# Two copies on ScalarE and two projections on TensorE, each one slot later in a software pipeline

### Which function is being tuned?

```python
# layer 0, xt = x as (B, 1024, 256)
qkv = (xt @ Wp.T + bp).reshape(B, -1, 4, 192)
q, k, v = jnp.split(qkv, 3, axis=-1)
attn = softmax(einsum('bihd,bjhd->bijh', q, k) * 64**-0.5, axis=2)
x = einsum('bijh,bjhd->bihd', attn, v).reshape(B, -1, 256) @ Wo.T + bo + xt
# layer 1, x as (B, 256, 1024)
h = group_norm(x, norm_w, norm_b)            # 8 groups of 32 channels
q, k, v = split(einsum('oc,bcn->bon', qkv_w, h), 3, axis=1)
attn = softmax(einsum('bcn,bcm->bnm', q, k) * 256**-0.5)
x = x + einsum('oc,bcn->bon', proj_w, einsum('bnm,bcm->bcn', attn, v)) + proj_b
```

### What does the change do?

In the body pass alone, `h0` and `h1` move from the task lists of slots 19 and 20 to those of slots 20 and 21. Since ScalarE and GpSimd both walk these lists, the copies and the subtractions move on both. The operations `m0` and `m1` stay on VectorE where they were. The fillers `g0` and `g1` move from slots 22 and 23 to 23 and 24, on TensorE, ScalarE and VectorE. Waits are worked out from the lists, so each names the same operations as before. Prologue and last pass are untouched.

```diff
     BODY: (0, None,
-        {..., 18: "Q1", 19: "K1", 22: "g0", 23: "g1", 26: "va", 30: "vb"},
+        {..., 18: "Q1", 19: "K1", 23: "g0", 24: "g1", 26: "va", 30: "vb"},
         {17: "G1", 19: "G2"},
-        {..., 18: ["s1"], 19: ["m0", "h0"], 20: ["m1", "h1"], 34: ["y0"], ...}),
+        {..., 18: ["s1"], 19: ["m0"], 20: ["m1", "h0"], 21: ["h1"], 34: ["y0"], ...}),
```

More of the change, by code:

```diff
@@ L77 @@
     BODY: (0, None,
-        {0: "K0", 1: "Q0", 7: "Va", 9: "Vb", 15: "W0", 16: "W1", 18: "Q1", 19: "K1", 22: "g0", 23: "g1", 26: "va", 30: "vb"},
+        {0: "K0", 1: "Q0", 7: "Va", 9: "Vb", 15: "W0", 16: "W1", 18: "Q1", 19: "K1", 23: "g0", 24: "g1", 26: "va", 30: "vb"},
         {17: "G1", 19: "G2"},
-        {9: ["O1a"], 13: ["O1b"], 15: ["VS"], 17: ["s0"], 18: ["s1"], 19: ["m0", "h0"], 20: ["m1", "h1"], 34: ["y0"], 37: ["y1"], 38: ["O0"]}),
+        {9: ["O1a"], 13: ["O1b"], 15: ["VS"], 17: ["s0"], 18: ["s1"], 19: ["m0"], 20: ["m1", "h0"], 21: ["h1"], 34: ["y0"], 37: ["y1"], 38: ["O0"]}),
     LAST: (0, (12, 14),
```

### Where does the old version spend its time?

How to read it: one execution, slowest core, us unless ns; L and a number is a source line. 1 busy time by engine, 2 the same in 40 slices (tenths; PEclk the granted TensorE clock), 3 DMA queues, 4 the chain that set the end, 5 groups by cost and what they waited for, 6 DMA issues and landing times.

```text
span 2983.0 us, 48869 instructions
## 1 busy us (share of the span) xinstructions
PE 2817.7 (94%) x15460; PEld 2365.7 (79%) x15460; DVE 2004.4 (67%) x3128; ACT 1806.7 (61%) x3146; POOL 1467.3 (49%) x825
## 2 busy tenths in 40 slices
PE   6899999999999999999999999999999999999978
PEld 5778787787887888878888877878778888788867
DVE  3776766767667576675866757676675766757653
ACT  3775665656657475665756657566575665657552
POOL 2654545554455454554545545454554545545432
PEclk9999999999999999999999999999999999999999
DMA  3220212102121011211202112021210212102000
GB/s 96 52 59 15 55 40 69 40 15 54 40 69 40 23 50 37 69 40 34 56 26 62 40 51 58 15 55 40 69 40 16 54 40 69 40 27 57 17 29 15
DMA packets 45931, 131.80 MB, mean 44 GB/s; under 512 B 8752, under 2 KB 10800, under 8 KB 45616
## 3 DMA queue, kind: packets, MB, share of 16 engines
q1 hardware_dynamic: 45616, 127.96, 16.4%
HBM read 35.66 MB, written 16.78 MB: 18 GB/s over the span
## 4 chain that ended last, share of the span: by engine, by line
issue 45%; POOL 37%; PE 13%; DVE 2%; DMA 1%; ACT 1%; POOLq 1%; SPq 1%; DVEq 0%; ACTq 0%
POOL probs L998 34%; PE ring L468 7%; PE tbank L618 2%; PE acc L468 2%; POOL chan_lo L1018 2%; POOL og_lo L1018 1%; PE acc L652 1%; PE acc L650 1%; DVE negmax L949 1%; POOLq L997 1%; DVE pt_lo L844 0%; DMA k_ll<-k_ll 0%; POOL rstd L1007 0%; DMA q_st<-o_f 0%; ACT pt_hi L689 0%
## 5 line engine op out<-in xcount | busy, mean ns | idle before, releaser
L998 POOL TENSOR_TENSOR probs<-probs,rden 128x1024 f32<-128x1024 f32 x640 | 1219.2, 1906 | 1264.0 <-DVE rden L955 1263.1
L689 ACT ACTIVATE pt_hi<-tbank 128x512 fp32r<-128x512 f32 x1280 | 699.0, 596 | 733.0 <-PE tbank L618 729.7
L844 DVE TENSOR_TENSOR pt_lo<-tbank,pt_hi 128x512 fp32r<-128x512 f32 x1280 | 819.6, 682 | 323.9 <-ACT pt_hi L689 318.4
L949 DVE TENSOR_REDUCE negmax<-ring 128x1 f32<-128x1024 f32 x640 | 778.7, 1217 | 143.9 <-PE ring L468 122.2
L697 ACT ACTIVATE probs<-ring,negmax 128x1024 f32<-128x1024 f32 x640 | 717.3, 1121 | 99.5 <-DVE negmax L949 90.6
L618 PE MATMUL tbank<-ident,probs 128*128 128x128 f32 x5120 | 682.5, 275 | 75.0 <-DVE pt_lo L844 43.8
L618 PEld LDWEIGHTS tbank<-ident,probs 128*128 128x128 f32 x5120 | 593.4, 142 | 192.7 <-DVE pt_lo L844 100.8
L468 PE MATMUL ring<-k_hh,q_st 128*128 128x512 f32 x1024 | 435.1, 425 | 37.3 <-ACT probs L697 32.6
L468 PE MATMUL ring<-k_ll,q_st 128*128 128x512 f32 x1024 | 403.6, 394 | 0.0
L652 PE MATMUL acc<-pt_lo,v_st 128*128 128x512 f32 x1024 | 402.5, 393 | 0.0
L650 PE MATMUL acc<-pt_hi,v_st 128*128 128x512 f32 x1024 | 400.5, 391 | 0.0
(11 more groups left out here) (104 smaller groups left out, 3493.6 us busy)
## 6 DMA issues: line engine op xcount, KB each, us to landing
k_hh<-k_hh SPq DMA_DIRECT2D x96, 256.0 KB, 2.9
k_ll<-k_ll SPq DMA_DIRECT2D x96, 256.0 KB, 4.3
resid<-in_x_dram SPq DMA_DIRECT2D x32, 512.0 KB, 4.2
out_dram<-resid SPq DMA_DIRECT2D x64, 256.0 KB, 2.1
x_stage<-in_x_dram SPq DMA_DIRECT2D x31, 512.0 KB, 3.3
q_st<-q_st SPq DMA_DIRECT2D x32, 256.0 KB, 3.6
q_st<-o_f SPq DMA_DIRECT2D x32, 256.0 KB, 3.8
q_st<-x_stage SPq DMA_DIRECT2D x32, 256.0 KB, 3.3
```

What stands on the lines that cost most here:

```text
L689: return nc.scalar.activation(dst, src, ACT.Identity, **kw)
L844: return nc.vector.tensor_tensor(dst, src, hi.bitcast(F32), ALU.subtract)
L949: nc.vector.tensor_reduce(negmax[:, b:b + 1], ring[ring_of(at, tile)][:, :], axis=AX.X, op=ALU.max, negate=True).then_inc(max_done, 1)
L998: pool.tensor_tensor(probs[:, b, :], probs[:, b, :], rden[:, b:b + 1].to_broadcast([P, HW]), ALU.mult).then_inc(norm_done, 1)
```

### How fast was the old version?

| what | value |
| --- | --- |
| median of three runs | 2986.86 us (2986.54 to 2992.28) |
| profiled execution, time and span | 2984.7 us, 2983.0 us |
| TensorE (PE) busy | 2817.7 us, 94% |
| VectorE (DVE) busy | 2004.4 us, 67% |
| ScalarE (ACT) busy | 1806.7 us, 61% |
| GpSimd (POOL) busy | 1467.3 us, 49% |
| TensorE clock granted, mean | 0.992 of full |

### What was predicted before the run?

The prediction took a loop of TensorE transposes, VectorE lower halves and ScalarE upper halves as the bound. 1.57 - 0.4 = 1.17 us a pass, 17.6 us in 15, gave 2986.9 - 17.6 = 2969 us, range 2955 to 2984.

### Did it help?

The edit cost 2.4% of the run time.

The changed kernel takes 3060.78 us (median; 3055.8 to 3066.28), the kernel before 2986.75 us beside it. The ratio is 1.0243, with a 95% interval of 1.023 to 1.0256. The forecast was 2969 us.

The account below looks back on a forecast made before the run.

Parts of the forecast that it names:

- ScalarE's place in the order: Body pass: with the copies one slot later ScalarE does upper halves first, saving VectorE 1.57 us in each pass.
- GpSimd's second subtraction: Before the query projection: it ends near 16.0, TensorE arrives near 15.7, returning about 0.4 us in each pass.
- Moving the query projection to slot 23: On TensorE in the body pass: no work added or removed; GpSimd gets time for its 2.37 us second subtraction.
- the forecast gain: Over the body passes: net 1.17 us in each, 17.6 us in 15 passes.
- The way to a slower kernel that the prediction named: At the projection: TensorE waits over 2 us for GpSimd's late second subtraction; about 2999 us; slower by over 0.2%: chance 0.11.

### Why was the prediction wrong?

The main cause of the loss: the change takes layer 1's query projection out of a slot in which it had stood between the last copies of the next image's keys and the scores that read them, and had hidden their landing. With it gone from there TensorE waits for the keys in each of 15 body passes, 62.9 us in all where it had been 0.7 us, and behind each of these waits its clock is lowered for some microseconds; its busy time for the same operations grew by 37.9 us. With the last two of the six copies of these keys left out, the changed kernel takes 2973.0 us instead of 3060.8, at a granted clock of 0.992 instead of 0.976, while the same omission hardly moves the kernel before (ratio 0.9987).

**Right: ScalarE's place in the order costs VectorE and TensorE time, and the copies one slot later give it back.** The forecast counted 0.41 + 1.16 = 1.57 us in a pass, 23.6 us in 15. TensorE's wait before its transposes fell from 43.8 to 19.5 us, that is by 24.3 us, and in a pass its two waits fell from 0.93 and 1.74 us to 0.42 and 0.63. With the copies alone moved VectorE's wait for ScalarE's upper halves fell from 318.4 to 295.3 us over the run. One detail was read too narrowly: the 1.16 us stood behind the copy of the second normalised half, for which ScalarE was idle for 0.95 us, and not behind the first one.

**Right in kind: GpSimd's second subtraction, which the query projection needs, comes a little late.** It was put at 0.4 us in a pass (the forecast's own times, 16.0 against 15.7, make 0.3). In the changed kernel itself it does not show, because the key wait gives GpSimd the time. With the two key copies left out the projection waits 12.5 us instead of 8.6, 3.9 us over the run, against the 6 us that 0.4 us make in 15 passes.

**Wrong: "Moving the query projection to slot 23 neither adds nor removes TensorE work. It gives GpSimd time."** The sum had no cost for this step. The work is the same, but its place was doing something: in the pass read, 2.84 us of projection (1314.22 to 1317.06) in which the last key copy, issued at 1312.50, could land. The prediction asked only what the projection itself waits for, and not what the operations behind it wait for. These are the scores of a new head pair, the one place in the pass that waits for that pair's key copies. Uncovering them cost 62.2 us more of waiting and, with it, the 37.9 us of slower work: of the 512-column matmuls at 0.55 us or longer, 123 stand behind these waits and 62 elsewhere, where the kernel before had 65 in all. With the projections alone moved, the kernel took 3056.96 us, nearly as much as with both parts. With the wait for the keys taken out of the changed kernel by leaving out the two copies, it was 11.9 us faster than the kernel before with the same omission; the forecast gain was 17.6 us.

**Left out: the clock.** The sum had waits only. Here idle time came twice: as itself, and as matmuls of 0.63 instead of 0.39 us behind it. With the projections alone moved the wait was 33.3 us and the growth in busy time 39.9 us, so the second cost can be the larger. The Trainium skill, in "TensorE: Matmul & The Clock Gate", section "HAM oscillation — how this bites in real kernels", tells of a kernel in which a DMA wait in each step lowers the clock each time, so that every step pays anew. This case's trace agrees: the wait comes in 15 of 15 body passes with slower matmuls behind each, and in one of these passes the granted clock is 0.68 and 0.64 in the two stretches of 5 us around and behind it, 1.00 in the stretch before.

**The way to a slower kernel that the prediction named was another one.** It had the projection waiting for GpSimd's subtraction, 2999 us. In the changed kernel that wait is 8.6 us, once, as before. With the copies alone moved it is real, 59.1 us, and that kernel took 3045.21 us; with the projections moved as well it is gone, and the wait for the keys stands in its place.

### What carries over to other kernels?

Before an operation is taken out of a slot, read what the next operation on that engine waits for and when that arrives: a wait that the profile hardly lists can be hidden by less than 1 us (here by an estimated 0.3 to 0.7 us). A DMA's issue time plus its median time to landing, set against the start of its reader, gives an estimate of this slack from the trace of the kernel before. A new TensorE gap that repeats in every pass is priced with the slower matmuls behind it, which here cost between 0.6 times (37.9 us of busy time for 62.2 us of added waiting) and 1.2 times (39.9 for 32.6 us, with the projections alone moved) as much as the gap itself.

### What was not expected of the hardware?

The clock did not answer to one gap's length alone. In the wait for the keys with the projections alone moved, gaps of about 2 us (1.89 to 2.16 us in 13 of 15 passes) were enough each time: slower matmuls follow within 1 us. But at another place of the pass, the scores behind a key projection, gaps of nearly the same length came out differently. In the kernel before the matmul behind the gap is put down at 0.80 us, in the changed kernel at 0.50 in one pass and at 0.80 in another:

```profile
1227.08 0.80 PE L468 MATMUL ring<-k_hh,q_st 128*128 128x512 f32 x1 [2.29 <-ACT probs L697]
```

```profile
1254.91 0.50 PE L468 MATMUL ring<-k_hh,q_st 128*128 128x512 f32 x1 [2.26 <-ACT probs L697]
...
1628.78 0.80 PE L468 MATMUL ring<-k_hh,q_st 128*128 128x512 f32 x1 [2.26 <-ACT probs L697]
```

What else decides it was not tried.
